# Attention epilogue by rows, with banks copied out and transposed, and three adjacency slots instead of four

## The chip, the cores and the metric

One NeuronCore of one Trainium2 chip runs the whole program. The time is the device time of one execution in microseconds (us). The engines are TensorE (PE), VectorE (DVE), ScalarE (ACT), GpSimd (POOL) and SyncE (SP), which issues the DMAs. Each runs its own list of instructions in order, and they are kept in step by semaphores.

## The reference

One graph attention layer over N = 8192 nodes of width 512, followed by an MLP of width 1024:

```python
h = _layernorm(x, ln1_g, ln1_b)
Wh = h @ W                                   # [8192, 64]
f_src = Wh @ a[:64, 0]; f_dst = Wh @ a[64:, 0]
e = f_src[:, None] + f_dst[None, :]
e = where(e >= 0, e, 0.2 * e)
att = softmax(where(adj > 0, e, -9e15), axis=1)   # adj is 8192 x 8192 int32
x = x + (att @ Wh) @ fc_w.T + fc_b
h2 = _layernorm(x, ln2_g, ln2_b)
x + gelu(h2 @ fc1_w.T + fc1_b) @ fc2_w.T + fc2_b
```

A row of adj with no neighbour takes the mean of Wh over all nodes, since all its logits are equal.

## The kernel before

**The form of the attention.** The exponential of a leaky ReLU of a sum falls into two products, one for a positive and one for a negative sum. So the kernel needs no 8192 x 8192 exponentials: for each of the two signs it multiplies a 0/1 mask with weights of the source nodes, and afterwards scales each target node's sum by a factor of its own (`a_bc` for positive, `c_bc` for negative). Each of the 16 blocks (`ib`) has 512 target nodes, and the 8192 sources are taken in 32 steps `q` of two tiles of 128. VectorE makes in each step two signs (`sign`, L704) and multiplies them by the adjacency (`mask_sign`, L716, one 512 KB tile of adj from the ring `adj_ring` of `RA` = 4 slots). ScalarE makes the two masks out of them by two ReLUs (L523, L524; a ring of 4). TensorE multiplies them by the weights (`wpos`, `wneg`; L897, L898) into two PSUM banks `ps_pos` and `ps_neg`, whose 128 rows are 64 of the high and 64 of the low half of the weights, and into a third, `ps_den`, for the denominators (L907, three rows in each of four strips).

**The epilogue before.** After the last step of a block VectorE reads the three banks in the first steps of the next block (`epilogue`, L728 to L752): it scales by `a_bc` and `c_bc` (which a DMA has spread over 128 partitions), adds the two into `comb` [128, 512], takes the denominators (TensorE sums them over the partitions by two products with ones: four small ones at q 1, L918, one of 128x512 at q 3, L923), finds empty rows and adds the mean of Wh for them. TensorE releases `ps_pos` and the others only after `attn_ps_free`, which VectorE gives at q 1; attention of q 0 waits for it (L892). Then `fc` (L931) multiplies a column block of `comb` by `fcw2` (fc_w.T twice, one under the other), and VectorE's `rows_and_stats` (L763) scales it by the reciprocal denominator and adds x, to which GpSimd has added fc_b (L436).

**The order of the work.** It is written out by hand. A block is 32 steps q in two halves of 16 steps c. In each half the MLP of an earlier half block (256 rows) is done: `FC1_AT`, `GELU_AT`, `SPLIT_AT`, `FC2_AT` say at which c each of the eight pieces h of fc1 (L953), of the two gelus (ACT, L531 and L533), of GpSimd's low part m_lo (L446) and of fc2 (L969) stands. `FC_AT`, `X2_AT`, `XN_AT`, `XT_AT`, `HI_AT`, `LO_AT` place the front part: fc, the row statistics (with GpSimd's power, L441), the normalisation, the transposes (L942) and the split. Both pieces h 0 and h 1 of fc1 stand at c 0, before attention of q 0. In ACT's order each step has its two ReLUs first, then the gelus. At c 15 VectorE's `finish_rows` (L789) waits for the last fc2 of the half. Block 0 has no MLP and prepares the weights, block 1 has only the front in its first half, and two more blocks without attention follow at the end. SyncE issues adj loads, the stores at c 5, the x loads at c 6, all from one list in order; a load of adj waits until its slot is free.

Of the kernel before, what the change touches and what calls it, by code (L numbers as in the profile page):

```python
# [15 lines left out]
P = 128  # L16
# [3 lines left out]
FE = F + 2  # L20
HID = 2 * D
# [10 lines left out]
RA = 4  # L32
# [10 lines left out]
EPI_CHAIN = 6  # L43
# [10 lines left out]
FC_AT = (5, 9)  # L54
X2_AT = (8, 11)
# [7 lines left out]
BIAS_AT = 6  # L63
# [11 lines left out]
FCB_AT = 30  # L75


def gat_layer(nc, x, adj_tiles, w, w_t, a, fc_wt, fc_b, ln1_g, ln1_b, ln2_g, ln2_b,
# [9 lines left out]
    with ctx:  # L88
# [29 lines left out]
        fcw2 = sb("fcw2", [P, D], F32)  # L118
        ident = sb("ident", [P, P], F32)
        ones = sb("ones", [P, P], F32)  # L120
# [3 lines left out]
        mean_wh = sb("mean_wh", [P, 1], F32)  # L124
# [53 lines left out]
        ac = small[:, 2:4, :]  # L178
        cols = small[:, 5:9, :]
        bd = small[:, 9:11, :]  # L180
        dmax = sb("dmax", [P, 3], F32)
        warm = sb("warm", [P, 2], F32)
# [4 lines left out]
        sac_dram = nc.dram_tensor("sac_dram", (3, N), F32, kind="Internal").ap()  # L187
# [5 lines left out]
        ps_wa, ps_misc = banks[6:8]  # L193
# [51 lines left out]
        ac_in = sem("ac_in")  # L245
        ac_free = sem("ac_free")
# [791 lines left out]
```

## Time and profile before

| | before |
|---|---|
| median of 3 runs | 1810.69 us (1810.41 to 1811.13) |
| the profiled execution | 1811.12 us |
| its span, first to last instruction | 1809.3 us |
| mean granted TensorE clock | 0.975 |
| busy: PE, weight loads, DVE, ACT, POOL | 92%, 68%, 88%, 72%, 25% |
| chain that ended last, by engine | PE 46%, DVE 34%, issue 11%, POOL 4%, ACT 3% |

Busy time is the union of an engine's instructions. Matmuls are pipelined, so a busy PE is not PE at its peak. The idle time in brackets in a row of the timeline is that of the instruction's engine just before it, and after the arrow stands what ended it. A clock of 1.00 is 2.4 GHz, 0.50 is 1.2 GHz.

### The profile page before, as it was taken

Reading aid. Unit: us, or ns where it says so; the run is one execution under the profiler, and the core shown is the slowest. Engines: PE = TensorE matmul, PEld = TensorE weight load, DVE = VectorE, ACT = ScalarE, POOL = GpSimd, SP = SyncE. Lnnn points to the kernel's source line nnn. Section 1 sums busy time; section 2 is a strip of 40 time slices with the busy share of each in tenths; the row PEclk is TensorE's granted clock in tenths of the full one; section 3 lists DMA queues with packets and bytes.
Section 4 is the critical chain, followed back from the end, with each engine's and each line's share of the span. In section 5 each row is a group of like instructions: output and inputs, shape, how many; then the busy total and the mean of one; then the engine's idle time right before and its main releaser. Section 6 shows DMA issues by size and latency. Waiting matters only on the chain.

```text
span 1809.3 us, 28066 instructions
## 1 busy us (share of the span) xinstructions
PE 1672.7 (92%) x10254; PEld 1232.8 (68%) x10286; DVE 1588.0 (88%) x2405; ACT 1297.7 (72%) x1733; POOL 455.9 (25%) x414
## 2 busy tenths in 40 slices
PE   6976679999999999999999999999999999999998
PEld 5873336766776767677667767676776677676777
DVE  7869899999989899999999999999999999989931
ACT  3546578777877777777778777777777787777822
POOL 1130102222223232222212222322232222322222
PEclk9977689999999999999999999999999999999999
DMA  5515666565556656565666556565656555555510
GB/s 201 196 56 199 216 205 215 182 225 186 192 189 193 208 194 215 182 224 178 224 188 199 192 175 213 192 216 182 226 177 226 188 191 192 199 197 198 181 47 24
DMA packets 96105, 338.53 MB, mean 187 GB/s; under 512 B 11747, under 2 KB 12067, under 8 KB 93926
## 3 DMA queue, kind: packets, MB, share of 16 engines
q1 hardware_dynamic: 95974, 336.82, 55.7%
q8 instruction: 78, 1.28, 0.3%
q14 instruction: 53, 0.43, 0.1%
HBM read 319.90 MB, written 16.88 MB: 186 GB/s over the span
## 4 chain that ended last, share of the span: by engine, by line
PE 46%; DVE 34%; issue 11%; POOL 4%; ACT 3%; DMA 1%; SPq 0%; DVEq 0%; ACTq 0%; PEldq 0%; POOLq 0%
PE bank L969 14%; DVE arena L704 13%; DVE arena L716 10%; PE bank L953 8%; PE bank L897 6%; PE bank L898 6%; PE bank L907 4%; PE bank L850 3%; POOL rstd L441 2%; DVE stats L766 2%; POOL m_lo L446 2%; DVE arena L763 2%; PE bank L836 1%; ACT mneg L524 1%; PE bank L942 1%
## 5 line engine op out<-in xcount | busy, mean ns | idle before, releaser
L716 DVE SCALAR_TENSOR_TENSOR arena<-arena 128x1024 bf16<-128x1024 int32 x512 | 690.0, 1348 | 27.7 <-DMA arena<-in_adj_tiles 9.1
L523 ACT ACTIVATE mpos<-arena 128x1024 fp32r<-128x1024 bf16 x512 | 542.6, 1060 | 232.3 <-DVE arena L716 228.1
L524 ACT ACTIVATE mneg<-arena 128x1024 fp32r<-128x1024 bf16 x512 | 536.3, 1048 | 0.0
L704 DVE TENSOR_SCALAR arena<-arena,negd 128x512 bf16<-128x512 f32 x1024 | 512.7, 542 | 22.1 <-ACT mneg L524 19.1
L897 PE MATMUL bank<-mpos,wpos 128*128 128x512 f32 x1024 | 449.1, 439 | 67.0 <-ACT mneg L524 38.5
L446 POOL TENSOR_TENSOR m_lo<-arena,m_hi 128x256 fp32r<-128x256 f32 x256 | 216.1, 849 | 835.7 <-ACT m_hi L533 835.7
L898 PE MATMUL bank<-mneg,wneg 128*128 128x512 f32 x1024 | 411.0, 401 | 0.0
L897 PEld LDWEIGHTS bank<-mpos,wpos 128*128 128x128 f32 x1024 | 197.6, 193 | 158.4 <-ACT mneg L524 76.5
L531 ACT ACTIVATE arena<-bank,fc_bias 128x256 f32<-128x256 f32 x256 | 118.8, 464 | 185.5 <-PE bank L953 140.7
L969 PE MATMUL bank<-fc_hi,m_hi 128*128 128x512 f32 x512 | 224.6, 439 | 27.3 <-POOL m_lo L446 26.3
L898 PEld LDWEIGHTS bank<-mneg,wneg 128*128 128x128 f32 x1024 | 198.9, 194 | 42.7 <-issue 11.1
L969 PE MATMUL bank<-fc_hi,m_lo 128*128 128x512 f32 x512 | 201.4, 393 | 0.0
L969 PE MATMUL bank<-fc_lo,m_hi 128*128 128x512 f32 x512 | 201.2, 393 | 0.0
L953 PEld LDWEIGHTS bank<-h_hi,fc_hi 128*128 128x128 f32 x1024 | 145.1, 189 | 54.7 <-issue 46.5
L953 PE MATMUL bank<-h_hi,fc_hi 128*128 128x256 f32 x1024 | 172.0, 290 | 5.5 <-PE bank L907 4.9
L969 PEld LDWEIGHTS bank<-fc_hi,m_hi 128*128 128x128 f32 x512 | 95.9, 187 | 114.2 <-issue 48.8
L441 POOL TENSOR_TENSOR rstd<-var_eps,minus_half 128x1 f32<-128x1 f32 x64 | 92.1, 1439 | 298.7 <-DVE var_eps L771 298.7
L953 PE MATMUL bank<-h_lo,fc_hi 128*128 128x256 f32 x1024 | 164.3, 283 | 0.0
L953 PE MATMUL bank<-h_hi,fc_lo 128*128 128x256 f32 x1024 | 164.0, 282 | 0.0
L907 PE MATMUL bank<-mneg,den_neg 128*3 128x512 bf16 x1024 | 162.0, 396 | 0.0
L907 PE MATMUL bank<-mpos,den_pos 128*3 128x512 bf16 x1024 | 162.0, 396 | 0.0
L953 PEld LDWEIGHTS bank<-h_lo,fc_hi 128*128 128x128 f32 x1024 | 140.7, 191 | 0.0
(113 smaller groups left out, 1693.6 us busy)
## 6 DMA issues: line engine op xcount, KB each, us to landing
arena<-in_adj_tiles SPq DMA_DIRECT2D x512, 512.0 KB, 3.9
xin<-in_x SPq DMA_DIRECT2D x16, 1024.0 KB, 4.8
arena<-in_x SPq DMA_DIRECT2D x32, 512.0 KB, 4.9
out<-arena SPq DMA_DIRECT2D x32, 512.0 KB, 5.4
arena<-sac_dram SPq DMA_DIRECT2D x49, 256.0 KB, 8.2
arena<-in_fc_wt SPq DMA_DIRECT2D x2, 2048.0 KB, 9.9
fcw<-in_fc_wt SPq DMA_DIRECT2D x2, 128.0 KB, 3.1
arena<-in_fc_b SPq DMA_DIRECT2D x1, 256.0 KB, 4.4
```

What stands on the lines that cost most here:

```text
L441: pool.tensor_tensor(rstd[:, t:t + 1], var_eps[:, t:t + 1], minus_half[:, t:t + 1], ALU.pow).then_inc(rstd2, 1)
L446: pool.tensor_tensor(m_lo[:, h % 2, :], gl[:, h % 2, :], m_hi[:, h % 2, :].bitcast(F32), ALU.subtract).then_inc(m_made, 1)
L523: act.activation(mpos[:, q % RM, :], src, ACT.Relu, scale=2.0).then_inc(masks, 1)
L524: act.activation(mneg[:, q % RM, :], src, ACT.Relu, scale=-2.0).then_inc(masks, 1)
L531: act.activation(gl[:, h % 2, :], ps_f[h % 2][:, 0:SUB], ACT.Gelu, bias=fc1_bias[:, h:h + 1])
L704: ins = dve.tensor_scalar(sign_ring[:, q % RS, u * BLK:(u + 1) * BLK], s_bc[:, par, :], negd[:, j:j + 1], 0.5, ALU.is_ge, ALU.subtract)
L716: dve.scalar_tensor_tensor(out=sign_ring[:, q % RS, :], in0=adj_ring[:, q % RA, :], scalar=0.0, in1=sign_ring[:, q % RS, :], op0=ALU.is_gt ...
L897: pe.matmul(ps_pos[:, :], wpos[:, j, :], mpos[:, r, cut], start=(j == 0), stop=(j == NT - 1))
L898: pe.matmul(ps_neg[:, :], wneg[:, j, :], mneg[:, r, cut], start=(j == 0), stop=(j == NT - 1))
L907: ins = pe.matmul(ps_den[o:o + 3, :], dw[:, j, :], half, start=(p == 0), stop=(p == NQ - 1), tile_position=(0, o))
L953: ins = pe.matmul(ps_f[h % 2][:, 0:SUB], wt[:, k, cut], v[:, k, :], start=(i == 0), stop=(i == 3 * KT - 1))
L969: ins = pe.matmul(ps_y[t][:, :], m[:, h % 2, cut], wt[:, h, :], start=False, stop=(h == HT - 1 and i == 2))
```

## The change

ScalarE copies the three banks out of PSUM (`sums`) at q 1, after its gelus there, and attention of q 0 waits for the three copies (`sums_made`). TensorE turns each of the three by four transposes at q 1, 2 and 3. VectorE gathers each at q 3, 4 and 5 by a reduction (high and low half in one row), so that target nodes stand on partitions. There the factors are per-row columns (`ac`), and one multiplication of [128, 8, 65] scales them; an add, a comparison, an add and a reciprocal follow at q 6. The four tiles of 66 columns (64 heads, the denominator, a flag for an empty row) are turned back by TensorE at q 5 and copied by ScalarE at q 7. `fc` moves from c 5 to c 7 and the first statistics from c 8 to c 9. `fc` now has 66 rows: under fc_w.T stand fc_b, which meets the denominator, and fc_b plus the mean's row, which meets the flag; a small product at q 8 and an add at q 14 of block 0 make it. Gone are the factors' broadcast DMAs (two of 256 KB per block), the two products with ones, GpSimd's additions of fc_b, and ScalarE's wait for the transposed factors ahead of block 0. `adj_ring` has three slots; a load waits for the mask three steps back instead of four. The buffers in the arena are placed anew; the first x load waits for the weights' stage to be read.

```diff
-RA = 4
+RA = 3
...
-EPI_CHAIN = 6
+EPI_CHAIN = 8
...
-FC_AT = (5, 9)
-X2_AT = (8, 11)
+FC_AT = (7, 9)
+X2_AT = (9, 11)
...
-BIAS_AT = 6
+EVAC_AT = 1
+TURN_AT = (1, 2, 3)
+GATHER_AT = (3, 4, 5)
+HP_AT = 5
+HT_AT = 7
...
-                             (fcw2[0:F, :], fc_wt), (fcw2[F:P, :], fc_wt)):
+                             (fcw[0:F, :], fc_wt), (fcw[F:F + 2, :], fc_b.broadcast_to([2, D]))):
...
-                sp.wait_ge(signed, ib * NQ + (q + 1))
-                sp.dma_start(adj_ring[:, q % RA, :],
-                             adj_tiles[bass.ds(ib, 1), q].rearrange("b p n -> (b p) n")
-                             ).then_inc(adj_in[q % RA], 16)
+                k = ib * NQ + q
+                sp.wait_ge(signed, k + 1)
+                sp.dma_start(adj_ring[:, k % RA, :], adj_tiles[ib, q]).then_inc(adj_in[k % RA], 16)
...
                     if attn and q == 3 * NQ // 4:
-                        if first:
-                            sp.wait_ge(bias3_made, 1)
-                        sp.wait_ge(ac_free, ib + 1)
-                        for k, dst in ((1, a_bc), (2, c_bc)):
-                            sp.dma_start(dst, sac_dram[k:k + 1, bass.ds(ib * BLK, BLK)]
-                                         .broadcast_to([P, BLK])).then_inc(ac_in, 16)
                         sp.wait_ge(s_free, ib + 1)
...
-                        if front and c == BIAS_AT:
-
-                            if isinstance(ib, int) and ib == 1:
-                                pool.wait_ge(fcb_in, 16)
-                            pool.wait_ge(x_in[odd], ib * 16)
-                            for t in range(TS):
-                                pool.tensor_tensor(x2[odd][:, t, :], x2[odd][:, t, :], fcb_bc, ALU.add
-                                                   ).then_inc(xb_made, 1)
...
+                    if steps[0][1] and q == EVAC_AT:
+
+                        act.wait_ge(attn_ps, ib)
+                        if ib == 1:
+                            act.wait_ge(stage2_read, 2)
+                        else:
+                            act.wait_ge(sums_ps, 3 * (ib - 1))
+                        for dst, src in zip(sums, (ps_pos, ps_neg, ps_den)):
+                            act.copy(dst, src[:, :]).then_inc(sums_made, 1)
+                    if steps[0][1] and q == HT_AT:
+                        act.wait_ge(hp_ps, ib)
+                        act.copy(hp_t, ps_x[0:F + 2, :]).then_inc(hp_made, 1)
...
+                if q == FCW_AT:
+                    dve.wait_ge(row_ps, 1)
+                    dve.tensor_tensor(fcw[F:F + 2, :], fcw[F:F + 2, :], ps_wh[1][F:F + 2, :], ALU.add
+                                      ).then_inc(fcw_made, 1)
...
-                if q == 0:
-                    dve.wait_ge(attn_ps, ib + 1)
-                    dve.wait_ge(ac_in, ib * 32 + 32)
-                    dve.wait_ge(comb_free, ib + 1)
-                    dve.tensor_tensor(comb, a_bc, ps_pos[:, :], ALU.mult).then_inc(epi_chain, 1)
-                    dve.tensor_tensor(tmp, c_bc, ps_neg[:, :], ALU.mult).then_inc(epi_chain, 1)
-                    dve.wait_ge(epi_chain, e + 1)
-                    h = P // 2
-                    dve.tensor_tensor(a_bc[0:h, :], a_bc[0:h, :], ps_den[0:h, :], ALU.mult).then_inc(den_parts, 1)
-                    dve.tensor_tensor(a_bc[h:P, :], c_bc[h:P, :], ps_den[h:P, :], ALU.mult).then_inc(den_parts, 1)
-                if q == 1:
-                    dve.wait_ge(den_parts, ib * 2 + 2)
-                    dve.sem_inc(attn_ps_free, 1)
-                    dve.wait_ge(epi_chain, e + 2)
-                    dve.tensor_tensor(comb, comb, tmp, ALU.add).then_inc(epi_chain, 1)
-                if q == 3:
-                    dve.wait_ge(den_col, ib + 1)
-                    dve.tensor_scalar(no_nb[:, :], ps_x[:, 0:TB], 0.0, None, ALU.is_equal).then_inc(epi_chain, 1)
+                if q in GATHER_AT:
+                    i = GATHER_AT.index(q)
+                    dve.wait_ge(sums_ps, 3 * ib + i + 1)
+                    if i < 2:
+                        dve.tensor_reduce(acc[:, :, i, 0:F], ps_x[:, :].rearrange("p (t h f) -> p t f h", h=2, f=F),
+                                          AX_X, ALU.add).then_inc(epi_chain, 1)
+                        dve.wait_ge(epi_chain, e + i + 1)
+                        dve.sem_inc(gathered, 1)
+                    else:
+                        pieces = ps_x[:, :].rearrange("p (t c u r) -> p t c u r", c=2, u=PAIR, r=32)[:, :, :, :, 0:3]
+                        dve.tensor_reduce(acc[:, :, :, F], pieces, AX_XY, ALU.add).then_inc(epi_chain, 1)
+                        dve.wait_ge(epi_chain, e + 3)
+                        dve.sem_inc(gathered, 1)
+                        rows = acc.rearrange("p t c f -> p (t c) f")
+                        scale = ac[:, ib * TB:(ib + 1) * TB, :].rearrange("p t c -> p (t c)")
+                        dve.tensor_tensor(rows, rows, scale.unsqueeze(2).broadcast_to([P, 2 * TB, G]), ALU.mult
+                                          ).then_inc(epi_chain, 1)
+                if q == GATHER_AT[2] + 1:
                     dve.wait_ge(epi_chain, e + 4)
-                    dve.tensor_tensor(den1[:, :], no_nb[:, :], ps_x[:, 0:TB], ALU.add).then_inc(epi_chain, 1)
+                    if ib > 0:
+                        dve.wait_ge(hp_ps, ib)
+                    dve.tensor_tensor(hp[:, :, 0:G], acc[:, :, 0, :], acc[:, :, 1, :], ALU.add).then_inc(epi_chain, 1)
                     dve.wait_ge(epi_chain, e + 5)
-                    dve.sem_inc(den_col_read, 1)
+                    dve.tensor_scalar(hp[:, :, G], hp[:, :, F], 0.0, None, ALU.is_equal).then_inc(epi_chain, 1)
+                    dve.wait_ge(epi_chain, e + 6)
+                    dve.tensor_tensor(den1[:, :], hp[:, :, F], hp[:, :, G], ALU.add).then_inc(epi_chain, 1)
+                    dve.wait_ge(epi_chain, e + 7)
                     dve.reciprocal(rden[:, :], den1[:, :]).then_inc(epi_chain, 1)
-                if q == 5:
-                    dve.wait_ge(den_sum, ib + 1)
-                    dve.tensor_scalar(c_bc, ps_x[:, :], 0.0, None, ALU.is_equal).then_inc(den_read, 1)
-                    dve.wait_ge(den_read, ib + 1)
-                    dve.wait_ge(epi_chain, e + 6)
-                    dve.scalar_tensor_tensor(out=comb, in0=c_bc, scalar=mean_wh[:, 0:1], in1=comb,
-                                             op0=ALU.mult, op1=ALU.add).then_inc(comb_made, 1)
-                    dve.wait_ge(comb_made, ib + 1)
-                    dve.sem_inc(ac_free, 1)
-
-            def rows_and_stats(n, half, t):
+
+            def rows_and_stats(ib, n, half, t):
                 slot, tile = x2[half][:, t, :], TS * half + t
                 c = n * (TS * MLP_CHAIN) + t * MLP_CHAIN
-                dve.wait_ge(xb_made, n * TS + (t + 1))
+                dve.wait_ge(x_in[half], ib * 16)
+                dve.wait_ge(epi_chain, ib * EPI_CHAIN)
...
-                if q == 0:
-                    pe.wait_ge(attn_ps_free, ib + 1)
+                if q == 0 and ib > 0:
+                    pe.wait_ge(sums_made, 3 * ib)
...
-            def denominators(ib, q):
-                if q == 1:
-                    pe.wait_ge(den_parts, ib * 2 + 2)
-                    for t in range(TB):
-                        ins = pe.matmul(ps_x[:, t:t + 1], a_bc[:, t * P:(t + 1) * P], ones[:, 0:1],
-                                        start=True, stop=True)
-                    ins.then_inc(den_col, 1)
-                if q == 3:
-                    pe.wait_ge(den_col_read, ib + 1)
-                    pe.matmul(ps_x[:, :], ones[:, :], a_bc, start=True, stop=True).then_inc(den_sum, 1)
+            def turn_sums(ib, i):
+                pe.wait_ge(sums_made, 3 * ib + i + 1)
+                if i > 0:
+                    pe.wait_ge(gathered, 3 * ib + i)
+                for t in range(TB):
+                    ins = pe.transpose(ps_x[:, t * P:(t + 1) * P], sums[i][:, t * P:(t + 1) * P], ident[:, :])
+                ins.then_inc(sums_ps, 1)
+
+            def turn_heads(ib):
+                pe.wait_ge(epi_chain, ib * EPI_CHAIN + 6)
+                for t in range(TB):
+                    ins = pe.transpose(ps_x[0:F + 2, t * P:(t + 1) * P], hp[:, t, :], ident[:, :])
+                ins.then_inc(hp_ps, 1)
             def fc(ib, n, half, t):
-                pe.wait_ge(comb_made, ib + 1)
+                pe.wait_ge(hp_made, ib + 1)
+                if ib == 0:
+                    pe.wait_ge(fcw_made, 1)
                 if t > 0:
                     pe.wait_ge(x2_made, n * TS + t)
                 c = (half * TS + t) * P
-                pe.matmul(ps_x[:, :], comb[:, c:c + P], fcw2[:, :], start=True, stop=True).then_inc(fc_ps, 1)
-                if half == NS - 1 and t == TS - 1:
-                    pe.wait_ge(fc_ps, n * TS + TS)
-                    pe.sem_inc(comb_free, 1)
+                pe.matmul(ps_x[:, :], hp_t[:, c:c + P], fcw[:, :], start=True, stop=True).then_inc(fc_ps, 1)
...
+                    if ib == 0 and q == MEAN_ROW_AT:
+                        pe.wait_ge(mean_made, 1)
+                        pe.matmul(ps_wh[1][0:F + 2, :], mean_col, fcw[0:F, :], start=True, stop=True
+                                  ).then_inc(row_ps, 1)
+                    if steps[0][1] and q in TURN_AT:
+                        turn_sums(ib - 1, TURN_AT.index(q))
+                    if steps[0][1] and q == HP_AT:
+                        turn_heads(ib - 1)
```

## Rows read from the trace of the kernel before

**Rows 1.** Windows: start:end, length, busy us (instructions) of PE, PEld, DVE, ACT, POOL, granted clock, DMA share, GB/s.

```profile
237.00:287.00 50.00, 34.35 (x180) 19.61 (x180) 47.75 (x74) 34.84 (x39) 5.75 (x4) 0.90 0.60 193
...
437.00:537.00 100.00, 96.53 (x586) 70.36 (x587) 92.71 (x136) 77.53 (x103) 27.00 (x24) 1.00 0.60 198
```

**Rows 2.** Timeline of PE: start, duration, engine, line, operation, tiles, count [idle before <- releaser].

```profile
534.60 0.47 PE L897 MATMUL bank<-mpos,wpos 128*128 128x512 f32 x1 [0.80 <-DVEq L736]
...
570.36 0.50 PE L969 MATMUL bank<-fc_hi,m_hi 128*128 128x512 f32 x1 [1.70 <-POOL m_lo L446]
...
732.98 0.47 PE L897 MATMUL bank<-mpos,wpos 128*128 128x512 f32 x1 [0.80 <-DVEq L736]
```

**Rows 3.** Timeline of PE, fc1 of h 0 and h 1 at a block's start.

```profile
530.70 0.71 PE L953 MATMUL bank<-h_hi,fc_hi 128*128 128x256 f32 x4 [0.32 <-PE bank L907]
...
533.16 0.64 PE L953 MATMUL bank<-h_lo,fc_hi 128*128 128x256 f32 x4
```

**Rows 4.** Timeline of ACT around the same boundary.

```profile
525.02 0.56 ACT L540 CAST h_hi<-bank 128x512 fp32r<-128x512 f32 x1
525.49 1.06 ACT L523 ACTIVATE mpos<-arena 128x1024 fp32r<-128x1024 bf16 x1
...
531.13 1.06 ACT L523 ACTIVATE mpos<-arena 128x1024 fp32r<-128x1024 bf16 x1 [3.54 <-DVE arena L716]
532.09 1.04 ACT L524 ACTIVATE mneg<-arena 128x1024 fp32r<-128x1024 bf16 x1
533.04 0.46 ACT L531 ACTIVATE arena<-bank,fc_bias 128x256 f32<-128x256 f32 x1
533.39 0.46 ACT L533 ACTIVATE m_hi<-bank,fc_bias 128x256 fp32r<-128x256 f32 x1
```

**Rows 5.** Timeline of DVE around the same boundary.

```profile
527.75 1.29 DVE L789 TENSOR_TENSOR arena<-bank,arena 128x512 f32<-128x512 f32 x2 [1.44 <-PEq L974]
...
529.87 1.23 DVE L716 SCALAR_TENSOR_TENSOR arena<-arena 128x1024 bf16<-128x1024 int32 x1
...
531.80 0.68 DVE L728 TENSOR_TENSOR arena<-arena,bank 128x512 f32<-128x512 f32 x1
...
533.70 0.69 DVE L733 TENSOR_TENSOR arena<-arena,bank 64x512 f32<-64x512 f32 x1
```

**Rows 6.** Groups of instructions by line and shape: busy us, mean ns | idle before.

```profile
L942 PE MATMUL bank<-ident,arena 128*128 128x128 f32 x256 | 40.4, 280 | 3.8 <-issue 2.3 <-DVE arena L776 1.5
...
L923 PE MATMUL bank<-arena,ones 128*128 128x512 f32 x32 | 16.5, 597 | 0.0
...
L918 PE MATMUL bank<-ones,arena 128*128 128x1 f32 x128 | 15.5, 242 | 0.0
```

**Rows 7.** Timeline: fc1 of h 4 on PE and its gelu on ACT.

```profile
555.80 0.64 PE L953 MATMUL bank<-h_lo,fc_hi 128*128 128x256 f32 x4
...
556.48 0.48 ACT L531 ACTIVATE arena<-bank,fc_bias 128x256 f32<-128x256 f32 x1 [2.62 <-PE bank L953]
```

**Rows 8.** Timeline of POOL and DVE in the same block.

```profile
552.75 3.71 POOL L436 TENSOR_TENSOR arena<-arena 128x512 f32<-128x512 f32 x2
...
553.10 2.20 DVE L716 SCALAR_TENSOR_TENSOR arena<-arena 128x1024 bf16<-128x1024 int32 x1
...
567.86 1.50 POOL L441 TENSOR_TENSOR rstd<-var_eps,minus_half 128x1 f32<-128x1 f32 x1 [6.26 <-DVE var_eps L771]
```

**Rows 9.** DVE's wait for adjacency in block 0; the page's line of adj DMAs.

```profile
205.07 1.23 DVE L716 SCALAR_TENSOR_TENSOR arena<-arena 128x1024 bf16<-128x1024 int32 x1 [4.50 <-DMA arena<-in_adj_tiles]
...
arena<-in_adj_tiles SPq DMA_DIRECT2D x512, 512.0 KB, 3.9
```

**Rows 10.** Timeline of PE behind the first block's end.

```profile
240.65 0.47 PE L897 MATMUL bank<-mpos,wpos 128*128 128x512 f32 x1 [2.95 <-DVEq L736]
...
243.79 0.80 PE L897 MATMUL bank<-mpos,wpos 128*128 128x512 f32 x1 [0.86 <-ACT mneg L524]
...
249.87 0.39 PE L898 MATMUL bank<-mneg,wneg 128*128 128x512 f32 x1
```

More of the change, by code:

```diff
@@ L10 @@
 AX_X = mybir.AxisListType.X
+AX_XY = mybir.AxisListType.XY
 F32 = mybir.dt.float32
@@ L20 @@
 FE = F + 2
+G = F + 1
 HID = 2 * D
@@ L117, in gat_layer @@
         m_lo = sb("m_lo", [P, 2, SUB], F32R)
-        fcw2 = sb("fcw2", [P, D], F32)
+        fcw = sb("fcw", [F + 2, D], F32)
         ident = sb("ident", [P, P], F32)
-        ones = sb("ones", [P, P], F32)
         negd = sb("negd", [P, NT], F32)
@@ L177, in gat_layer @@
         sd = small[:, 0:2, :]
-        ac = small[:, 2:4, :]
-        cols = small[:, 5:9, :]
-        bd = small[:, 9:11, :]
+        cols = small[:, 2:5, :]
+        bd = small[:, 5:7, :]
+        ac = part(45, 1)[:, 0:2 * NT].rearrange("p (n c) -> p n c", c=2)
         dmax = sb("dmax", [P, 3], F32)
-        warm = sb("warm", [P, 2], F32)
+        warm = sb("warm", [P, 3], F32)
         no_nb = sb("no_nb", [P, TB], F32)
@@ L192, in gat_layer @@
         ps_wh = banks[4:6]
-        ps_wa, ps_misc = banks[6:8]
+        ps_wa = banks[6]
         ps_dt, ps_dmax, _, ps_s = ps_t
@@ L380, in block_sp @@
                     if c == LOAD_AT and front:
+                        if ib == 1 and half == 0:
+                            sp.wait_ge(stage2_read, 2)
                         if has_store(ib, half):
@@ L487, in _ @@
             keep(NB - 1, 1)
-            act.activation(warm[:, 1:2], warm[:, 0:1], ACT.Exp)
+            act.activation(warm[:, 2:3], warm[:, 0:1], ACT.Exp)
             act.wait_ge(s_ps, 1)
-            act.copy(sact[:, 0, :], ps_s[0:NT, 0:P]).then_inc(sact_sb, 1)
+            act.copy(s_rows, ps_s[0:NT, 0:P]).then_inc(s_sb, 1)
             act.wait_ge(cols_set, 3)
@@ L493, in _ @@
             act.activation(bd[:, 1, :], cols[:, 0, :], ACT.Exp, scale=SLOPE).then_inc(exps_set, 1)
-            act.activation(ac[:, 0, :], cols[:, 1, :], ACT.Exp, scale=1 - SLOPE).then_inc(exps_set, 1)
-            act.activation(ac[:, 1, :], cols[:, 2, :], ACT.Exp, scale=SLOPE - 1).then_inc(exps_set, 1)
-            act.wait_ge(ac_ps, 1)
-            for c in range(2):
-                act.copy(sact[:, 1 + c, :], ps_misc[0:NT, c * P:(c + 1) * P]).then_inc(sact_sb, 1)
+            act.activation(ac[:, :, 0], cols[:, 1, :], ACT.Exp, scale=1 - SLOPE).then_inc(exps_set, 1)
+            act.activation(ac[:, :, 1], cols[:, 2, :], ACT.Exp, scale=SLOPE - 1).then_inc(exps_set, 1)
             def high_weights(p):
@@ L618, in _ @@
             dve.wait_ge(exps_set, 4)
-            step = 2
+            step = 3
             for i in range(3):
@@ L813, in block_dve @@
                         if front and c == X2_AT[t]:
-                            rows_and_stats(n + 1, half, t)
+                            rows_and_stats(ib, n + 1, half, t)
                         if front and c == XN_AT[t]:
```

110 lines of the change are left out of this document (46 added, 64 removed).

## The prediction

> **What bounds the kernel now.** I read the busy time by windows first. In a window of 100 us from the steady stretch TensorE (PE) is busy 96.5 us, VectorE (DVE) 92.7, ScalarE (ACT) 77.5, and the granted clock is full [rows 1]. So PE is the bound from block 2 to block 15. In the first half of block 1 it is DVE: 47.75 of 50 us, with PE at 34.35 [rows 1]. Then I read the timeline for the idle time noted before PE's instructions, which says where the missing 3.5 us lie. Attention restarts after a block's end at 534.60 and, two blocks on, at 732.98, so a block takes 99.2 us; before it PE idles 0.80 us for VectorE's release of the banks, and once per block it idles 1.70 us for GpSimd's m_lo [rows 2]; the rest are gaps of 0.3 between kinds of matmul. Little can be won on PE: 3.5 us times 14 blocks is 49 us if every idle moment went. Any new wait of PE is paid in full. So I follow the waits, not VectorE's saved instructions.
>
> **Wait one: the banks at q 0.** All clock times are those of the block boundary at 530 us. PE does fc1 for h 0 and 1 in 530.70 to about 533.65 (0.48 per group of four matmuls, the last started at 533.16) and then needs the three sum banks [rows 3]. Now VectorE reads them itself after its mask 0, in four instructions from 531.80, and PE resumes at 534.60. After the change ACT copies them, in its order at q 1, behind the relus of q 0, the gelus of h 0, the relus of q 1 and the gelus of h 1. VectorE starts no earlier than now, since finish_rows waits for PE's last fc2 (DVE idles 1.44 us before 527.75), and its mask 0 starts at 529.87 [rows 5]. ACT therefore starts the relus of q 0 at 531.13 as now and the second gelu of h 0 at 533.39, 0.35 after the first [rows 4], so ACT is free at 533.75. VectorE's mask 1 is no longer behind four instructions and is there by 533. Relus of q 1: two at 0.95 (the distance of the present starts), to 535.65. Gelus of h 1, 0.71: to 536.36. Three copies of 128x512 out of PSUM: the cast of that size took 0.56 and the next instruction began 0.47 after it [rows 4], so 2 x 0.47 + 0.56 = 1.5, to 537.9. PE resumes at 537.95 instead of 534.60: **+3.35 us per block**. Nothing hides it: PE has nothing else in its order before attention 0. Behind PE's wait stand fc2 h 0, the turns and every later matmul. Lower bound 0.7 (only the copies, 1.5, less the present 0.8), upper bound 5 (copies at twice the cast's time).
>
> **Wait two: the head copy at q 7.** fc moves from q 5 to q 7 and reads what ACT copies at q 7, after ACT's gelus of h 4. These wait for PE's fc1 of h 4, which stands directly before fc in PE's order: its last group starts at 555.80, and ACT, idle, starts the gelu at 556.48 [rows 7]. So PE stands from the end of fc1 (556.28) through latency 0.2, gelus 0.71, copy 0.5 and the release: **+1.5 us per block**. The second half pays nothing, the heads being there. Bounds: 0.5, if ACT's gelus fell before, and 2.5, if ACT is late by a relu.
>
> **PE's own work.** Removed per block: four small denominator products (15.5 us / 16 = 0.97) and the product with ones (16.5 / 16 = 1.03). Added: sixteen transposes; the present ones cost 40.4 / 64 = 0.63 per four [rows 6], four times that is 2.5. fc has the same 512 moving columns with 66 rows as with 128; I take no change (bounds -1 and +1 us per block, since no row shows 66 rows). Net **+0.5 us**. The turns of q 2 and 3 wait for VectorE's reductions of q 3 and 4. Walking the order on from 537.95: turn 0 near 540.8, its reduction at 541.4 to 542.1, turn 1 near 544.6; the margins are 2 and 1 us, so I take nothing there (up to +2 if a strided reduction out of PSUM costs twice the 0.68 of a 128x512 instruction [rows 5]). The heads at q 5 come when VectorE has just made them; nothing, or +0.5.
>
> **VectorE and GpSimd.** VectorE loses four instructions, 531.80 to 534.39 [rows 5], three more of full width (3 x 0.65) and three tiny ones, together 5.2 us; it gains two reductions, a scale of 520 elements, an add of 260 and small ones, 3.3 at those sizes. GpSimd's bias adds go: 3.71 us in which VectorE's mask took 2.20 instead of 1.23 [rows 5, 8]; with the signs beside it that is some 2 us per half. So VectorE gets about 6 us per block back. It is not the bound: this buys only the part of PE's 1.7 us wait that it causes. That wait is for m_lo behind rstd (1.50 us at 567.86 [rows 8]), which waits for VectorE's statistics at q 11. These now hang on ACT: relu 8 stands behind gelu h 4 and the head copy, sign 10 waits for relu 8, and the first statistics have moved from q 8 to q 9. By the same walk the statistics come 5.0 us later, PE 5.35 later: **-0.4 us** (bounds -1.7 and +1).
>
> Sum per steady block: 3.35 + 1.5 + 0.5 - 0.4 = 4.95; fourteen blocks: +69.
>
> **The ends.** Block 0: with three adjacency slots SyncE passes each step one VectorE step later (mask and signs, 529.87 to 531.80 [rows 5], say 2.1), and the two 2 MB weight loads with it. The adjacency tile behind the second held VectorE 4.50 us [rows 9]; I add 2.1 for each load and 0.6 for the row added to fcw: +5. Block 1, first half, is VectorE's: -2 of the epilogue, -2 of the adds, -4; the ac rows' DMAs were beside other work. Tail: +0.5 of PE, +1.5 of q 7, +0.6 at the heads: +2.6; no attention waits for banks there. Together +3.6. In the steady stretch a tile lands in 3.9 us [rows 9] and three slots leave two steps of about 3.1 less VectorE's own; a store and an x load in the queue eat the rest near q 7 and q 23, which VectorE's new slack takes up: nothing.
>
> **The clock.** Full in the steady stretch. At the end of block 0 PE idled 2.95 us before 240.65; at 243.79 the same matmul took 0.80 instead of 0.47 and the next 0.63, and by 249.87 it was 0.39 again [rows 10]: 6 us at 1.2 GHz, which cost some 2.4. The new idle at q 0 is 4.1 us, longer, but PE is dense around it where there it had idled often. I let half the blocks fall. In these PE is late anyway when m_lo comes, so 1.3 of the 2.4 comes back: 14 x 0.5 x 1.1 = +8. The Trainium skill ("TensorE: Matmul & The Clock Gate", HAM oscillation) tells of a kernel that waited in every tile and began each tile at the low clock; by that rule every block falls, which is rival (a). The trace's one long idle at a block's end agrees (2.95 us, and half speed 3 us later [rows 10]); the 0.80 us waits of the other blocks do not test it.
>
> Sum: 69 + 3.6 + 8 = +81 on the profiled execution's own 1811.12 (span 1809.3 and 1.8 around it), 0.4 above the median of 1810.69: 1892; I say **1890**.
>
> **Rivals.** (a) *The clock falls in every block*, and the stall is not given back: 14 x 2.4 = 34 instead of 8: 1811 + 69 + 4 + 34 = 1918. For it: [rows 10]; against: PE's density. Chance 0.13. (b) *Only one wait bites*: ACT's order is as read, but the relus of q 1 or the gelus overlap PE's fc1 better than walked, so wait one is 1.5 and wait two 1: 14 x (1.5 + 1 + 0.5 - 0.4) + 4 = +40, 1851. Chance 0.14. (c) *The slots*: the adjacency tile at q 7 and q 23 is late by one step of 2.6 and VectorE hands it to PE in one of two halves: 14 x 2.6 = +36 more, 1926; for it the 4.50 us in block 0, against it the slack of 6 us. 0.05. (d) *The other side: VectorE, not PE, sets the pace.* At 92.7 busy of 100 with the present waits it may. Place: masks through every block; price: its 6 us per block let ACT run ahead, relu 1 stands ready, the banks are copied under fc1, and PE's idle 3.5 falls to 1 with 0.5 more work: 14 x -2 = -28, block 1's -4: 1779 to 1800. It decides where PE idles less than 0.8 us at q 0. Against it: VectorE waits for PE at the block's end. 0.07. (e) no change in sum, 0.04. Forecast 0.57.
>
> **Range and chances.** What this kernel's measurement can tell from no change is about 0.2%, 3.6 us. Cases slower by more hold 0.89, within 0.04, faster 0.07. Low 1848 takes in (b), high 1920 the forecast with +2 per block, and (a).
>
> **What would show it.** In the profile after: PE idle 4 us before attention 0, for ACT's copies, in every block; PE idle 1.5 us before fc, for ACT, at the first half only; a block period near 104 us; DVE busy near 87 of 100, PE's clock below 1.00 in some windows. The prediction is wrong if the wait at q 0 is below 2 us, or if the period is below 101.

## The result and the profile after

The changed kernel takes 1908.99 us (median of 4 runs, 1908.18 to 1911.73) beside 1810.55 for the kernel before (4 runs): a ratio of 1.0548, with a 95% interval of 1.053 to 1.0567. It is slower by 98 us, where +81 was forecast; the direction was right and 1909 lies in the range (1848 to 1920), but the size was 17 us short. The profiled execution took 1908.29 us, with a span of 1906.5.

The page of the kernel after: busy time by engine, then the chain that ended last.

```profile
PE 1705.4 (89%) x10350; PEld 1262.5 (66%) x10382; DVE 1498.5 (79%) x2375; ACT 1327.8 (70%) x1795; POOL 334.4 (18%) x350
...
PE 53%; DVE 23%; issue 10%; ACT 8%; POOL 4%; DMA 1%; SPq 0%; DVEq 0%; ACTq 0%; PEldq 0%; POOLq 0%
```

Its windows, with the columns of [rows 1]: one of 100 us from the steady stretch, then two of 5 us around a block's start.

```profile
437.00:537.00 100.00, 91.59 (x550) 67.36 (x550) 81.40 (x127) 72.96 (x99) 19.09 (x19) 0.98 0.56 181
550.00:555.00 5.00, 0.91 (x4) 0.67 (x4) 4.27 (x5) 5.00 (x9) 1.40 (x2) 1.00 0.82 195
555.00:560.00 5.00, 4.75 (x21) 3.42 (x24) 1.57 (x3) 2.74 (x3) 0.00 (x0) 0.66 0.65 235
```

Against [rows 1] VectorE has 81 busy of 100 us instead of 93. Half of that is only the longer block: per block its busy time fell from 92 to 86 us (0.93 of 99.2, 0.81 of 105.9). The relief came, and did not pay for PE's new waits. PE has 91.6 instead of 96.5. Its granted clock is 1.00 in 550 to 555, where it hardly works, and 0.66 in the 5 us behind, where it works again.

One block on PE, from the timeline of the kernel after (columns of [rows 2]), answers to [rows 2] and [rows 3].

```profile
546.01 0.39 PE L893 MATMUL bank<-mneg,den_neg 128*3 128x512 bf16 x2
...
549.18 0.64 PE L941 MATMUL bank<-h_lo,fc_hi 128*128 128x256 f32 x4
554.09 0.47 PE L883 MATMUL bank<-mpos,wpos 128*128 128x512 f32 x1 [4.27 <-ACT arena L523]
...
554.86 0.46 PE L884 MATMUL bank<-mneg,wneg 128*128 128x512 f32 x1
555.56 0.63 PE L952 MATMUL bank<-arena 128*128 128x512 bf16 x1 [0.25 <-issue]
555.63 0.99 PE L957 MATMUL bank<-fc_hi,m_hi 128*128 128x512 f32 x1
556.42 0.63 PE L957 MATMUL bank<-fc_lo,m_hi 128*128 128x512 f32 x1
...
558.51 0.60 PE L905 MATMUL bank<-ident,arena 128*128 128x128 f32 x4
558.87 0.48 PE L883 MATMUL bank<-mpos,wpos 128*128 128x512 f32 x1
...
569.70 0.63 PE L911 MATMUL bank<-ident,arena 128*66 128x128 f32 x4 [0.24 <-DVE arena L741]
...
578.48 1.13 PE L922 MATMUL bank<-fcw,arena 66*128 66x512 f32 x2 [1.39 <-ACT arena L526]
...
592.01 0.50 PE L957 MATMUL bank<-fc_hi,m_hi 128*128 128x512 f32 x1 [0.21 <-POOL m_lo L429]
...
640.30 0.50 PE L957 MATMUL bank<-fc_hi,m_hi 128*128 128x512 f32 x1 [1.36 <-POOL m_lo L429]
...
659.81 0.77 PE L883 MATMUL bank<-mpos,wpos 128*128 128x512 f32 x1 [4.25 <-ACT arena L523]
```

Read the brackets: 4.27 us for ACT's bank copies, 0.24 for the heads, 1.39 for ACT's head copy, 0.21 and, 48 us later in the second half, 1.36 for m_lo. Then read the durations: behind the long idle the first fc2 product takes 0.99 and the next 0.63; at the full clock they take 0.58 and 0.39 (e4 below). The bracket of 0.25 at 555.56 is no idle time: the trace holds only 32 of the 64 bias products (L952) beside all 64 of their weight loads, and the missing one fills it. From the first long wait to the last (341.44 to 1717.89) thirteen periods average 105.9 us; before it was 99.2 [rows 2], except for one block of 101.2. Fourteen times 6.7 us, less those 2, are 92 of the 97 us by which the profiled executions differ; the other 5 lie at the ends.

ACT at the same start, which answers to [rows 4].

```profile
547.15 1.06 ACT L503 ACTIVATE mpos<-arena 128x1024 fp32r<-128x1024 bf16 x1 [3.54 <-DVE arena L710]
548.11 1.04 ACT L504 ACTIVATE mneg<-arena 128x1024 fp32r<-128x1024 bf16 x1
549.06 0.45 ACT L511 ACTIVATE arena<-bank,fc_bias 128x256 f32<-128x256 f32 x1
549.42 0.46 ACT L513 ACTIVATE m_hi<-bank,fc_bias 128x256 fp32r<-128x256 f32 x1
549.78 1.05 ACT L503 ACTIVATE mpos<-arena 128x1024 fp32r<-128x1024 bf16 x1
550.72 1.05 ACT L504 ACTIVATE mneg<-arena 128x1024 fp32r<-128x1024 bf16 x1
551.67 0.47 ACT L511 ACTIVATE arena<-bank,fc_bias 128x256 f32<-128x256 f32 x1
552.02 0.47 ACT L513 ACTIVATE m_hi<-bank,fc_bias 128x256 fp32r<-128x256 f32 x1
552.38 1.57 ACT L523 COPY arena<-bank 128x512 f32<-128x512 f32 x3
```

ACT is 5.0 us of 5 busy in this stretch. The banks are complete when PE's last product of the block before ends (546.01 and 0.39), but their copies stand behind the relus and gelus of two steps and end at 553.95. PE starts 0.14 later.

The waits of the kernel after: who waited where, for whom, us in total, times, longest.

```profile
POOL rstd L424 <- DVE var_eps L762: 326.7, 64, 49.7
...
PE bank L883 <- ACT arena L523: 63.5, 15, 4.3
...
DVE arena L710 <- DMA arena<-in_adj_tiles: 47.3, 32, 5.6
...
PE bank L957 <- POOL m_lo L429: 24.9, 34, 1.4
...
PE bank L922 <- ACT arena L526: 20.9, 15, 1.4
```

The large rows of GpSimd and VectorE do not count by themselves, since neither is the bound. The waits of PE are the ones to add up. The costs of the new operations, by line and shape (columns of [rows 6]):

```profile
L922 PE MATMUL bank<-fcw,arena 66*128 66x512 f32 x128 | 67.0, 604 | 20.9 <-ACT arena L526 20.9
L905 PE MATMUL bank<-ident,arena 128*128 128x128 f32 x192 | 29.6, 277 | 0.0
L523 ACT COPY arena<-bank 128x512 f32<-128x512 f32 x48 | 25.1, 610 | 0.0
...
L722 DVE TENSOR_REDUCE arena<-bank 128x256 f32<-128x512 f32 x32 | 22.1, 692 | 53.1 <-PE bank L905 53.1
L911 PE MATMUL bank<-ident,arena 128*66 128x128 f32 x64 | 10.5, 288 | 6.8 <-DVE arena L741 6.8
```

In the kernel before, fc had 128 rows:

```profile
L931 PE MATMUL bank<-fcw,arena 128*128 128x512 f32 x128 | 66.0, 597 | 3.1 <-DVE arena L752 3.1
```

### The profile page after: what moved, and what is told of

Read it like the earlier page. It is cut to its first block, busy times and chain, and to the rows that moved or that the text cites. A ratio compares the mean times of both kernels' runs of the same rounds, so it can differ in the third digit from the quotient of the medians.

```text
span 1906.5 us, 28203 instructions
## 1 busy us (share of the span) xinstructions
PE 1705.4 (89%) x10350; PEld 1262.5 (66%) x10382; DVE 1498.5 (79%) x2375; ACT 1327.8 (70%) x1795; POOL 334.4 (18%) x350
## 4 chain that ended last, share of the span: by engine, by line
PE 53%; DVE 23%; issue 10%; ACT 8%; POOL 4%; DMA 1%; SPq 0%; DVEq 0%; ACTq 0%; PEldq 0%; POOLq 0%
PE bank L957 17%; PE bank L941 10%; PE bank L883 7%; PE bank L884 7%; DVE arena L698 6%; DVE arena L710 6%; PE bank L893 4%; PE bank L840 3%; ACT mneg L504 3%; POOL rstd L424 2%; DVE stats L757 2%; DVE arena L754 2%; POOL m_lo L429 2%; ACT mpos L503 2%; ACT m_hi L513 1%
## 5 line engine op out<-in xcount | busy, mean ns | idle before, releaser
L710 DVE SCALAR_TENSOR_TENSOR arena<-arena 128x1024 bf16<-128x1024 int32 x512 | 670.1, 1309 | 68.8 <-DMA arena<-in_adj_tiles 47.3
L698 DVE TENSOR_SCALAR arena<-arena,negd 128x512 bf16<-128x512 f32 x1024 | 468.9, 500 | 123.5 <-ACT mneg L504 120.6
L883 PE MATMUL bank<-mpos,wpos 128*128 128x512 f32 x1024 | 458.6, 448 | 106.3 <-ACT arena L523 63.5
L884 PE MATMUL bank<-mneg,wneg 128*128 128x512 f32 x1024 | 415.6, 406 | 0.0
L429 POOL TENSOR_TENSOR m_lo<-arena,m_hi 128x256 fp32r<-128x256 f32 x256 | 210.1, 825 | 1057.3 <-ACT m_hi L513 1057.3
L957 PE MATMUL bank<-fc_hi,m_hi 128*128 128x512 f32 x512 | 232.1, 453 | 24.9 <-POOL m_lo L429 24.9
L957 PE MATMUL bank<-fc_lo,m_hi 128*128 128x512 f32 x512 | 205.8, 402 | 0.0
L957 PEld LDWEIGHTS bank<-fc_hi,m_hi 128*128 128x128 f32 x512 | 99.9, 195 | 113.9 <-issue 56.5
```

The lines of the kernel that those rows point to most:

```text
L429: pool.tensor_tensor(m_lo[:, h % 2, :], gl[:, h % 2, :], m_hi[:, h % 2, :].bitcast(F32), ALU.subtract).then_inc(m_made, 1)
L698: ins = dve.tensor_scalar(sign_ring[:, q % RS, u * BLK:(u + 1) * BLK], s_bc[:, par, :], negd[:, j:j + 1], 0.5, ALU.is_ge, ALU.subtract)
L710: dve.scalar_tensor_tensor(out=sign_ring[:, q % RS, :], in0=adj_ring[:, k % RA, :], scalar=0.0, in1=sign_ring[:, q % RS, :], op0=ALU.is_gt ...
L883: pe.matmul(ps_pos[:, :], wpos[:, j, :], mpos[:, r, cut], start=(j == 0), stop=(j == NT - 1))
L884: pe.matmul(ps_neg[:, :], wneg[:, j, :], mneg[:, r, cut], start=(j == 0), stop=(j == NT - 1))
L957: ins = pe.matmul(ps_y[t][:, :], m[:, h % 2, cut], wt[:, h, :], start=False, stop=(h == HT - 1 and i == 2))
```

## The experiments

Theory A was the sum of PE's waits: each new wait of PE is paid in full, with a fall of the clock behind the long one. The rivals varied: VectorE's pace with three adjacency slots (B in e1, e3, e5 and e6, S in e11 and e12), a wait that moves to the next place in the order (B in e2, e8), another cause of the slow matmuls (C), and in e7 a pace set by VectorE throughout (D) or nothing at all (E). "To before" is the ratio of each kernel to the kernel before timed beside it (medians 1810.55 for the changed kernel, 1811.28 for e1 to e4, 1812.25 for e5 to e8, 1814.11 for e9 to e12). These medians drift by 4 us, so differences of 3 to 5 us to the changed kernel (e2, e5, e11) are not clear of the noise. The steady period is the average of thirteen blocks in the trace; for the kernel before it is 99.3.

| kernel | median us | to before, 95% interval | steady period us |
|---|---|---|---|
| after | 1908.99 | 1.0548 [1.0530, 1.0567] | 105.9 |
| e1 bank copies first | 1860.60 | 1.0276 [1.0258, 1.0293] | 102.8 |
| e2 head copy first | 1905.04 | 1.0553 [1.0506, 1.0599] | 105.7 |
| e3 both first | 1850.96 | 1.0226 [1.0207, 1.0245] | 102.1 |
| e4 idle filled | 1886.75 | 1.0414 [1.0390, 1.0438] | 104.3 |
| e5 old places in half 2 | 1906.38 | 1.0511 [1.0479, 1.0543] | 105.9 |
| e10 GpSimd split first | 1881.18 | 1.0375 [1.0354, 1.0395] | 104.1 |
| e11 after, 4 slots | 1904.11 | 1.0500 [1.0478, 1.0521] | 105.8 |
| e8 all edits | 1781.96 | 0.9830 [0.9803, 0.9857] | 97.3 |
| e12 e8 with 4 slots | 1780.52 | 0.9823 [0.9799, 0.9848] | 97.3 |
| e6 before, 3 slots | 1845.81 | 1.0194 [1.0153, 1.0234] | 101.2 |
| e7 before, no bias add | 1793.14 | 0.9886 [0.9857, 0.9916] | 97.9 |
| e9 before, split first | 1780.85 | 0.9838 [0.9807, 0.9870] | 97.0 |

**e1: the bank copies first.** In `block_act`, `EVAC_AT = 1` became 0 and its block went ahead of the gelus:

```diff
+                    if steps[0][1] and q == EVAC_AT:      # 0
+                        ...
+                            act.copy(dst, src[:, :]).then_inc(sums_made, 1)
                     for h in range(HT):
                         ...
-                    if steps[0][1] and q == EVAC_AT:      # 1
```

> The changed kernel, with ScalarE's three bank copies moved from behind the gelus of q 1 to q 0, ahead of the gelus there. Theory A (TensorE waits for ScalarE's order at q 0, and its clock falls after that idle time): the wait falls from 4.27 us to about 0.8, as before the change, the clock stays full, and 14 blocks give back (3.4 + 1.4) us each: 1909 - 67 = 1842 us. Rival B (VectorE with three adjacency slots sets the pace, the wait at q 0 only shows it): TensorE waits for masks in the steps behind it instead, and no more than 20 us come back: 1889 or more.

PE's timeline of e1, one block:

```profile
544.17 0.47 PE L883 MATMUL bank<-mpos,wpos 128*128 128x512 f32 x1 [0.92 <-ACT arena L513]
...
559.94 0.63 PE L911 MATMUL bank<-ident,arena 128*66 128x128 f32 x4 [1.47 <-DVE arena L741]
...
568.75 1.12 PE L922 MATMUL bank<-fcw,arena 66*128 66x512 f32 x2 [1.39 <-ACT arena L526]
...
582.28 0.50 PE L957 MATMUL bank<-fc_hi,m_hi 128*128 128x512 f32 x1 [0.22 <-POOL m_lo L429]
```

The wait fell from 4.27 to 0.92 and the clock no longer falls behind it: it stayed at 1.00 in the windows from 437 to 837. The time fell by 48 us, more than rival B's 20 and less than the 67 of theory A: at the heads PE now waits 1.47 for VectorE instead of 0.24, and fourteen times that difference is 17. PE arrives there earlier; VectorE's place in its order has not moved.

**e2 and e3: the head copy first, then both.** The block of `q == HT_AT` was moved ahead of the same loop.

> The changed kernel, with ScalarE's head copy at q 7 ahead of the gelus of h 4. Theory A: the 1.40 us before fc goes in 14 blocks and in the tail, -20 us: 1889. Rival B: the wait moves to the next step that hangs on ScalarE (gelu h 4 is later by the copy, 0.5 us), and less than 7 us come back: 1902 or more.

> Both of the moves together. Theory A: they add up, 1909 - 67 - 20 = 1822 us; what is left over the kernel before (12 us) is the second half's wait for m_lo (1.35 us in 14 blocks = 19, less 1.5 us won in the first half). Rival B (slots and VectorE's pace): not under 1870.

In e2 the wait before fc is gone, and behind it PE's wait for m_lo is 1.39 (`589.83`) instead of 0.21. The time fell by 4 us, no more than the noise, and the ratio to before not at all: theory A's 20 did not come, and the wait moved, as rival B had it. e3 keeps the waits for the heads (1.48) and m_lo (1.38), and is 58 us below the changed kernel, not 87. Rival B's floor of 1870 is passed, and the waits that are left hang on VectorE's and GpSimd's chains.

**e4: the idle filled.** PE does 18 matmuls, whose result nobody reads, ahead of its wait at q 0:

```diff
+                if q == 0 and ib > 1:
+                    for _ in range(18):
+                        pe.matmul(ps_x[:, :], wpos[:, 0, :], mpos[:, 0, 0:BLK], start=True, stop=True)
```

> The changed kernel, with 18 products of 128x512 that nobody reads put into TensorE's idle time at q 0, from block 2 on (18 x 0.23 = 4.1 us of the 4.27). It tells the clock from the wait. Theory A (the idle time makes the clock fall, and that costs 1.4 us per block): the granted clock is 1.00 from block 2 on, bias and fc2 h 0 behind the wait take 1.6 us and not 2.95, and the time falls by 14 x 1.4 = 20 us to 1889. Rival C (the slow matmuls there have another cause, as ScalarE's and TensorE's use of the banks): the clock still falls or the time stays, 1909 or some us more for the products.

PE's timeline of e4:

```profile
551.46 4.27 PE L879 MATMUL bank<-mpos,wpos 128*128 128x512 f32 x18
555.79 0.50 PE L886 MATMUL bank<-mpos,wpos 128*128 128x512 f32 x1
...
556.60 0.40 PE L887 MATMUL bank<-mneg,wneg 128*128 128x512 f32 x1
556.83 0.60 PE L955 MATMUL bank<-arena 128*128 128x512 bf16 x2
557.09 0.58 PE L960 MATMUL bank<-fc_hi,m_hi 128*128 128x512 f32 x1
557.50 0.39 PE L960 MATMUL bank<-fc_lo,m_hi 128*128 128x512 f32 x1
...
558.66 0.60 PE L908 MATMUL bank<-ident,arena 128*128 128x128 f32 x4
```

PE is blocked just as long, but busy. From the last attention product to the turn it takes 2.06 us (556.60 to 558.66), against 3.65 in the changed kernel (554.86 to 558.51), and the kernel is 22 us faster: 1.6 us per block are the clock's fall alone. This is the cleanest of the runs, since no order changed, and rival C falls. The granted clock is 1.00 from 537 to 837, but 0.98 from 437 to 537: there it fell once behind the 1.39 us wait before fc. The waits for m_lo sum to 24.3 us, as in the changed kernel (24.9), so the time lost to the low clock did not come back there.

**e5, e10 and e11: where the waits for m_lo come from.** e5 put fc and the statistics of the second half back to their old places; e10 let GpSimd do its split of h 5 (m_lo) ahead of rstd; e11 gave the changed kernel its fourth adjacency slot back.

```diff
-FC_AT = (7, 9)
-X2_AT = (9, 11)
+FC_AT = ((7, 9), (5, 9))          # e5, by half
+X2_AT = ((9, 11), (8, 11))
...
-SPLIT_AT = (2, 4, 5, 5, 8, 12, 12, 12)
+SPLIT_AT = (2, 4, 5, 5, 8, 11, 12, 12)   # e10; the rstd loop behind the split loop
...
-RA = 3
+RA = 4                            # e11
```

> The changed kernel, with fc and the first statistics of the second half only back at c 5 and c 8. Theory A (TensorE's new wait of 1.35 us for m_lo in the second half comes from the later statistics: q 9 lies behind the ReLUs of q 8, and these behind the gelus of h 4): the wait goes, 14 x 1.35 = 19 us: 1890. Rival B (three slots: VectorE idles 2.8 us for adjacency tiles in q 21 to 23, and is late with everything behind): the wait stays, 1905 or more.

> The changed kernel with the same move on GpSimd. Both waits for m_lo (0.20 in the first and 1.35 us in the second half) go: 14 x 1.55 = 22 us, 1909 - 22 = 1887. If another wait behind takes their place: 1903 or more.

> The changed kernel with a fourth adjacency slot (two of the copied banks lie where the normalised rows and the turned heads lie at other times). Theory S (the third slot's loss reaches TensorE here as it did in the kernel before, where it cost 28 to 35 us): VectorE's waits for tiles fall from 47 us to about 10, the second half's m_lo wait of 1.35 us shrinks, 1909 - 20 or more: 1889 or less. Theory A (VectorE's slack of some 18 of 100 us takes the slots up; the m_lo wait comes from the statistics' new place): 1900 to 1906, mostly block 0's 4 us.

e5 cut the second half's wait from 1.35 to 0.42, which would be 13 us, and gained 3, within the scatter (1901.6 to 1911.3). At the block's start its clock was low from the first matmul.

```profile
534.84 0.50 PE L957 MATMUL bank<-fc_hi,m_hi 128*128 128x512 f32 x1 [0.42 <-POOL m_lo L429]
...
554.34 0.76 PE L883 MATMUL bank<-mpos,wpos 128*128 128x512 f32 x1 [4.27 <-ACT arena L523]
...
556.71 0.99 PE L957 MATMUL bank<-fc_hi,m_hi 128*128 128x512 f32 x1
...
559.20 0.48 PE L957 MATMUL bank<-fc_hi,m_lo 128*128 128x512 f32 x1
```

The half speed runs from 554.34 to 559.20 here, from about 555.5 to 558.5 in the changed kernel's block at 554.09. In e5 all fourteen blocks are of this long kind (5.1 to 5.3 us from the restart to the turn), in the changed kernel only those at 341.44, 659.81 and 1717.89 (4.9 to 5.3 us), with 4.4 us in the others. That is 10 us more in sum, which takes the gain. Why the low stretch starts earlier is open. By the wait itself two thirds of it hang on the new places of fc and the statistics; by the time nothing can be told. e10 removed both waits for m_lo (0.20 and 1.35) and gained 28 us, where 22 had been expected; the waits at q 0 (4.1) and fc (1.39) stayed. e11 brought VectorE's waits for adjacency from 47.3 to 6.1 us and the time down by 5, while the waits for m_lo stayed (24.8 us in sum, against 24.9): the slots were not what held the changed kernel.

**e6, e7 and e9: the same three things in the kernel before.** e6 has three slots (`RA = 3`, a ring by `k % RA`), e7 leaves GpSimd's two bias adds out (so fc_b is missing from its result), e9 has e10's move of the split.

> The kernel before, with three adjacency slots and nothing else changed. Theory A: VectorE's waits for adjacency tiles grow from 9 us to some 45, but TensorE is the bound and has masks in store; only block 0, where VectorE is the bound, grows by 4 us: 1815. Rival B (the slots reach TensorE): 14 blocks pay at least 1.3 us each: 1830 or more.

> The kernel before without GpSimd's two additions of fc_b per half (fc_b is left out of the result). VectorE gets 2 us per half back that it lost beside them. Theory A (VectorE's pace touches TensorE only by the statistics at q 11 and the 1.70 us wait for m_lo): that wait goes in 14 blocks and block 1 gains 2 us: 1811 - 26 = 1785. Rival D (VectorE sets the pace of the whole block): -60 us. Rival E (TensorE hides all of it): within 4 us of 1811.

> The kernel before, with GpSimd's low half of h 5 at c 11 ahead of the second power instead of c 12 behind it. If the 1.70 us wait for m_lo is only GpSimd's order, it goes in 14 blocks: 1811 - 24 = 1787 us. If it is VectorE's pace, which has no slack there, another wait takes its place: 1805.

The waits of e6:

```profile
DVE arena L715 <- DMA arena<-in_adj_tiles: 49.5, 38, 5.7
PE bank L968 <- POOL m_lo L445: 44.2, 32, 1.8
```

VectorE waits as long for adjacency as in the changed kernel (49.5 and 47.3 us), yet here it costs 34 us, not the 4 of theory A: 89 to 93 of 100 us are busy on VectorE, and PE's waits for m_lo grow from 26.3 to 44.2 us in sum (1.81 in the first half, and 0.96 in the second, which had none in the steady blocks). These 18 us are measured; the way to them, through VectorE's statistics, is argued, and three falls of the clock (behind waits of 1.8 us) and 3 us before the first block start hold a part of the rest. With VectorE at 81 of 100 the same waits cost 5 us (e11). e7 gains 19 us, of 26 expected: without the adds PE's 1.70 for m_lo [rows 2] is 0.45. e9 gains 33 us with the one move, where 24 had been expected: that wait is gone.

**e8 and e12: everything.** e8 is e3 with e5's places, the heads' product one step later (`HP_AT = 6`) and e10's split; e12 is e8 with four slots.

> The changed kernel with all its new waits moved out of the way: bank copies at q 0 and head copy at q 7 ahead of the gelus, fc and first statistics of the second half back at c 5 and c 8, the heads' transposes one step later (q 6), and on GpSimd the low half of h 5 at c 11 ahead of the second power. Theory A: of the 102.1 us per block with both copies first, the two m_lo waits (1.38 and 1.35) and the wait for the heads (1.5) go: 97.9, so 1851 - 59 = 1792 us, below the kernel before. Rival B (waits only move to the next neighbour, as the head copy's did): 1830 or more.

> The kernel with all new waits moved out of the way (1782 us) with a fourth adjacency slot. Theory A: TensorE has no more wait that VectorE's tiles cause (98.3 of 100 us busy), so only block 0 gains, 4 us: 1778. Theory S: 10 us or more.

Steady windows, first e8's:

```profile
437.00:537.00 100.00, 98.14 (x611) 72.06 (x611) 87.78 (x137) 81.32 (x108) 19.68 (x20) 1.00 0.59 197
```

and e9's:

```profile
437.00:537.00 100.00, 98.30 (x605) 71.93 (x607) 93.97 (x139) 79.45 (x105) 28.67 (x25) 1.00 0.63 207
```

Both keep PE busy 98 us of 100. The fourth slot of e12 changes nothing that stands clear of the noise. e8 is 127 us faster than the changed kernel and 1.7% faster than the one before, but e9, the old epilogue with one move, is as fast (1780.85 against 1781.96, periods 97.0 and 97.3). With its waits moved out of the way and the same split on GpSimd, the new epilogue costs PE nothing and saves it nothing: the 98 us lay in the order, not in the new operations.

## Why the prediction was right in direction and short in size

The steps in us per steady block; PE's own work is what is left of 6.7.

| step | forecast | measured | from |
|---|---|---|---|
| q 0, bank copies | +3.35 | +3.47 | 4.27 less 0.80 |
| fc, head copy | +1.5 | +1.4 | bracket at 578.48 |
| heads | 0 to +0.5 | +0.24 | bracket at 569.70 |
| m_lo | -0.4 | -0.15 | 0.20 + 1.35 less 1.70 |
| clock | +0.6 | +1.7 | restart to turn: 1.6 more than at the full clock in eleven blocks, 2.1 to 2.4 in three |
| PE's own work | +0.5 | 0 | the rest |
| sum | 5.5 | 6.7 | period 105.9 less 99.2 |

- **What bounds it: right.** PE was the bound before and is so after; its new waits are paid, and VectorE's relief did not offset them. The 6 us per block that it was to get back came (92 to 86), but that is 81 of 100 us in the longer period, not the 87 that the prediction gave: with its own numbers, 92 less 6 in 104, it would have been 83. The relief was not worthless: with it the three slots cost 5 us (e11) instead of 34 (e6).
- **Waits one and two: right**, to 0.12 and 0.1 us. The order of ACT read from the code and laid over the timeline [rows 4] was enough. e1 and e2 show that these are their causes. What their sum could not show is how little of them comes back when one alone goes.
- **The clock: the step that failed.** I let it fall in half of the blocks, for 2.4 us with 1.3 given back at the wait for m_lo. It fell behind the long wait in every block (granted 0.97 to 0.98 in every window of 100 us from 337 to 1037, where before it was 1.00), for 1.7 us on average, and by e4 nothing came back: 24 us by the trace, 22 by e4, instead of 8. Rival (a) had the occurrence right and the price too high, 34. My price came from block 0 [rows 10], where PE idled often around the low stretch and the low clock lasted 6 us; here it lasted 3 to 5 us behind the restart. Whether PE's density, my argument against rival (a), shortened it is not shown; it did not prevent it. The Trainium skill ("TensorE: Matmul & The Clock Gate", HAM oscillation) tells of one kernel that began each tile at the low clock behind its wait; this trace agrees that the fall comes in every block, with a first fc2 product of 0.99 us behind each of the fourteen long idles, though in four of them, as at 554.09, the first products behind the idle still ran at the full clock (0.47, then 0.39).
- **m_lo: half missed.** The first half's wait went from 1.70 to 0.20, which is more than the 0.4 forecast. It is PE's wait before fc that covers it: without that wait it is 1.39 (e2), while without the one at q 0 (e1) or the fall of the clock (e4) it stays at 0.2. That the second half would get one of 1.35 was not in the walk, which stopped at the first half. e10 shows that it hangs on GpSimd's order (split behind rstd); e11 that it does not come from the slots. By e5, 0.93 of the 1.35 hang on the new places of fc and the statistics in that half; what holds the rest was not settled.
- **The heads** were a small term, taken as nothing or 0.5: 0.24 us per block, 3 us.
- **PE's own work** was put 0.5 us too high, within its bounds. A transpose of four took 0.60 to 0.63, but in the flow of PE only 0.36 of it (558.51 to 558.87), so sixteen cost 1.4 and not 2.5. The fc with 66 rows took 604 ns, against 597 with 128 rows before: no gain, as taken. The strided reduction took 692 ns, near 0.68 [rows 5], not twice that.
- **The ends:** +3.6 forecast, +5.4 measured: 1.9 up to the first long wait and 3.5 behind the last block.
- **Rival (c), the slots: right on VectorE, wrong on PE.** Its waits for adjacency grew to 47.3 us, from 9.1. e11 prices them at 5 us here. In the kernel before they cost 34 (e6), so VectorE's slack was rightly set against them.
- **Rival (d) fell:** VectorE did not set the pace. But e7 and e9 show that VectorE's and GpSimd's chain to m_lo was worth 19 to 33 us in the kernel before; the forecast used 0.4 us of it per block, and 1.3 more in half of them beside the clock.

Taken one at a time the edits give back 48 us (e1, the wait at q 0 with the clock's share), 4 (e2), 3 (e5) and 28 (e10): 83, and 5 more with the slot (e11). Together they give 127 (e8) and 128 (e12). e8 also has the heads one step later, which was not run alone: their wait was 0.24 us per block in the changed kernel, 3 us in all. The rest of the difference fits what was lost in the single runs: 17 us at the heads in e1 (1.47 instead of 0.24), 17 at m_lo in e2 (1.39 instead of 0.21), 10 to the longer low stretch of the clock in e5.

## What to carry to other kernels

Before a copy or a product is moved to another engine, read that engine's order between the moment when the input is ready and the copy, and add up everything that stands ahead: here 1.5 us of copies became 4.3 us of idle time on the bound engine, and the copies one step earlier, ahead of the gelus, gave 48 us back. Relief of an engine that is not the bound pays only where the bound engine waits for it; ask which short wait of the bound engine hangs on it, as on GpSimd's split behind a one-column power, whose move gave 33 us in the old kernel (e9). Count on removed waits to reappear: follow the chain until the next instruction of the bound engine that waits for another one, and move those places together.

## What the runs showed of the hardware

- An idle stretch of TensorE of 4.27 us in an otherwise dense stream brought the granted clock to the lower of its two levels (1.2 and 2.4 GHz) in each of fourteen blocks. In eleven the half speed began somewhere in the first 1.5 us behind the restart and lasted some 3 us; in three (341.44, 659.81, 1717.89) it was there from the first product on and lasted 4 to 5 us. It cost 1.7 us per block by the trace and 1.6 by e4.
- Shorter idles mostly left the clock at 1.00: those of 0.80 and 1.70 in the kernel before, of 0.92, 1.47 and 1.39 in e1. But it fell for some 3 us once in the kernel before, behind an idle of 1.80 us, three times in e1 and twice in e4 behind the 1.39 before fc, and in e6 behind 1.79. In the kernel before:

```profile
1066.69 0.50 PE L969 MATMUL bank<-fc_hi,m_hi 128*128 128x512 f32 x1 [1.80 <-POOL m_lo L446]
...
1068.21 0.63 PE L897 MATMUL bank<-mpos,wpos 128*128 128x512 f32 x1
```

- GpSimd's adds of 128x512, which took 1.85 us each [rows 8] beside VectorE's masks, cost the kernel before 19 us (e7), though GpSimd was busy only 27 of 100 us.
- ScalarE's copy of 128x512 out of PSUM took 610 ns each and 1.57 us for three in a row, so 0.48 from start to start.
